# Gated expert rows are added into the output by an accumulating scatter, and the mixing stage goes

**Profiler page.** How to read it: one execution, slowest core, us unless ns; L and a number is a source line. 1 busy time by engine, 2 the same in 40 slices (tenths; PEclk the granted TensorE clock), 3 DMA queues, 4 the chain that set the end, 5 groups by cost and what they waited for, 6 DMA issues and landing times. The chain is left out here.

```text
span 1776.7 us, 28841 instructions
## 1 busy us (share of the span) xinstructions
PE 1453.4 (82%) x9972; PEld 753.3 (42%) x9973; DVE 1191.6 (67%) x1711; ACT 843.3 (47%) x1708; POOL 553.2 (31%) x387
## 2 busy tenths in 40 slices
PE   5984999999999999997576888752599999999950
PEld 3550222222222222222333444432488888888840
DVE  5656899999999999990464676326555555555526
ACT  2321887888888888885134334410122222322210
POOL 1005999999600000000222222010143333333310
PEclk8995999999999999998768777555699999999985
DMA  3646664554421112002545555327412221121239
GB/s 113 222 181 179 143 167 131 169 184 138 131 74 44 31 31 79 1 2 75 133 88 156 147 156 127 132 86 280 161 60 59 60 59 57 54 59 55 60 98 309
DMA packets 141094, 199.52 MB, mean 112 GB/s; under 512 B 24792, under 2 KB 102873, under 8 KB 139467
## 3 DMA queue, kind: packets, MB, share of 16 engines
q1 hardware_dynamic: 119563, 140.13, 27.3%
q0 software_dynamic: 17216, 54.02, 9.5%
q10 hardware_dynamic: 4224, 4.19, 0.7%
HBM read 118.76 MB, written 78.80 MB: 111 GB/s over the span
## 5 line engine op out<-in xcount | busy, mean ns | idle before, releaser
L1092 DVE TENSOR_REDUCE sa_half_maxs<-sa_psm 128x2 f32<-128x1024 f32 x512 | 604.3, 1221 | 51.5 <-PE sa_psm L960 43.2
L1076 ACT ACTIVATE sa_p<-sa_pss 128x512 f32<-128x512 f32 x1024 | 533.0, 603 | 92.0 <-PE sa_pss L1003 91.8
L1003 PE MATMUL sa_pss<-sa_q,sa_k 49*128 49x512 f16 x1024 | 312.9, 386 | 8.1 <-DMA sa_q<-sa_max_row 0.4
L1018 PE MATMUL sa_pso<-sa_p,sa_v 128*32 128x512 f32 x2048 | 275.2, 609 | 18.8 <-ACT sa_o L1054 9.4
L960 PE MATMUL sa_psm<-sa_k,sa_q 48*128 48x512 f16 x1024 | 261.7, 396 | 30.3 <-DMA sa_k<-dram_sa_qk_parts 19.0
L2267 ACT ACTIVATE moe_h<-moe_psh,moe_b 128x256 f32<-128x256 f32 x312 | 122.3, 475 | 318.7 <-PE moe_psh L2204 251.6
L1003 PEld LDWEIGHTS sa_pss<-sa_q,sa_k 49*128 49x128 f16 x1024 | 77.7, 94 | 321.6 <-ACT sa_p L1076 265.7
L2165 POOL DMA_INDIRECT dram_expert_outputs<-moe_eo,targets x78 | 93.0, 1193 | 260.4 <-DVE moe_eo L2299 248.2
L2291 DVE CAST moe_h1h<-moe_h 128x2048 f16<-128x2048 f32 x39 | 47.9, 1229 | 186.7 <-ACT moe_h L2267 186.7
L2202 PE MATMUL moe_psh<-moe_hh,w_high 128*128 128x256 f16 x624 | 170.7, 274 | 0.0
L2204 PE MATMUL moe_psh<-moe_hh,w_low 128*128 128x256 f16 x624 | 170.7, 274 | 0.0
(11 more groups left out here) (202 smaller groups left out, 1918.4 us busy)
## 6 DMA issues: line engine op xcount, KB each, us to landing
sa_w_stage<-in_w POOLq DMA_DIRECT2D x32, 512.0 KB, 5.3
dram_sa_v<-qkv_v_sb SPq DMA_DIRECT2D x8, 1024.0 KB, 4.8
dram_sa_qk_parts<-qkv_part SPq DMA_DIRECT2D x16, 512.0 KB, 6.0
sa_v<-dram_sa_v SPq DMA_DIRECT2D x16, 512.0 KB, 5.7
dram_w_high<-sa_w_high POOLq DMA_DIRECT2D x32, 256.0 KB, 2.4
dram_w_low<-sa_w_low POOLq DMA_DIRECT2D x32, 256.0 KB, 3.3
dram_sa_raw<-sa_o SPq DMA_DIRECT2D x4, 2048.0 KB, 9.1
dram_ca_raw<-x_o_sb SPq DMA_DIRECT2D x8, 1024.0 KB, 4.9
```

Of the source, the lines that this page charges most:

```text
L1003: pe.matmul(ps_s[place % SBANKS][:], k_st[u][rows, j0 + j, kt * kp:(kt + 1) * kp], q_st[u][rows, j0 + j, half * HALF:(half + 1) * HALF], s ...
L1018: mm = pe.matmul(ps_o[h * VW:(h + 1) * VW, :], v_st[u][:, kt, v_at:v_at + VW], probs[n % PSLOTS][h][:], start=(kt == 0), stop=(kt == key_t ...
L1076: act.activation(probs[n % PSLOTS][h][:], ps_s[place % SBANKS][:], ACT.Exp, scale=float(DH) ** -0.5).then_inc(read, 1)
L1092: dv.tensor_reduce(half_maxs[U % 2][:, at % 2, :, c], ps_m[z][:], AX_X, ALU.max).then_inc(taken, 1)
```

**Old kernel.**

| | us |
|---|---|
| median of three runs | 1769.06 |
| the profiled execution's own time | 1778.51 |
| its span, first to last instruction | 1776.7 |
| routing, from its first DMA issue to that of the experts | 1211.0 to 1260.4 |
| experts, to the first DMA issue of the mixing stage | 1260.4 to 1721.9 |
| mixing, to the end of the span | 1721.9 to 1776.7 |

**Computes.**

```
q  = LN(x);               x = x + MHA(q, q)          # self-attention, 16 heads
qc = LN(x); kv = LN(ctx); x = x + MHA(qc, kv)        # cross-attention to 77 context tokens
h  = LN(x)
vals, idx = top_k(h @ rw.T + rb, 2)                  # 8 experts, the best two for a token
gates     = softmax(vals)
eo[e]     = gelu(h @ fc1_w[e].T + fc1_b[e]) @ fc2_w[e].T + fc2_b[e]      # 256 -> 1024 -> 256
out       = x + gates[0] * eo[idx[0]] + gates[1] * eo[idx[1]]            # for every token
```

**Patch.** The mixing stage is gone. Cross-attention stores its residual rows straight into `out`. Routing turns the gates into a table in DRAM, one float for each pair of choice and token, and keeps `rows`, which entry of that table a slot has. In the expert loop GpSimd gathers a tile's gates (two indirect DMAs of 128 single floats), VectorE multiplies the tile's result by them, and the scatter adds the rows to `out`. Spare slots get a target beyond the last row and are dropped by a bounds check. As a token's two rows may stand in neighbouring tiles, a scatter first waits until the one before it has landed.

```diff
 def route_phase(...)
+        ident = sb("ident", [P, P]);  gates = sb("gates", [P, TOP, NT]);  gates_turned = sb("gates_turned", [TOP * NT, P])
@@ sync
-                                 (place_no, "place_no"), (spare, "spare")):
+                                 (place_no, "place_no"), (spare, "spare"), (ident, "ident")):
                 ...                                    # the 32 weight loads
+                sp.wait_ge(gates_kept, 1)
+                sp.dma_start(gate_rows.rearrange("(t p) a -> t (p a)", p=P), gates_turned[:]).then_inc(gates_stored, 16)
                 sp.wait_ge(w_loaded, 16 * 4 * E)
+                sp.wait_ge(gates_stored, 16)
@@ scalar
+                act.wait_ge(gates_ready, 2)
+                act.activation(gates_turned[:], ps_gates[:], ACT.Copy).then_inc(gates_kept, 1)
@@ tensor, between the counts and the first of the tables' matmuls
+                pe.wait_ge(gates_ready, 1)
+                pe.transpose(ps_gates[:], gates[:].rearrange("p k t -> p (k t)"), ident[:]).then_inc(gates_ready, 1)
@@ vector
-                dv.wait_ge(consts, 16 * 9)
+                dv.wait_ge(consts, 16 * 10)
-                step(dv.tensor_copy(numbers_i[:], row_to[:]))
-                step(dv.tensor_tensor(target_f[:], row_to[:], spare_to[:], ALU.add))
-                own()
-                step(dv.tensor_scalar(tokens[:], numbers_i[:], N - 1, None, ALU.bitwise_and))
-                step(dv.tensor_copy(targets[:], target_f[:]))
+                step(dv.tensor_copy(rows[:], row_to[:]))
+                step(dv.tensor_copy(spare_i[:], spare_to[:]))
+                own()
+                step(dv.tensor_scalar(tokens[:], rows[:], N - 1, None, ALU.bitwise_and))
+                own()
+                step(dv.tensor_tensor(targets[:], tokens[:], spare_i[:], ALU.bitwise_or))
                 own()
 def expert_phase(...)
@@ gpsimd
+                def gather_gates(t):
+                    u = t % 2
+                    if t >= 2:
+                        pool.wait_ge(eo_ready[u], t // 2)
+                    for j in range(JT):
+                        pool.indirect_dma_start(
+                            out=gate[u][:, j:j + 1], out_offset=None, in_=gate_rows,
+                            in_offset=bass.IndirectOffsetOnAxis(
+                                ap=rows[:, t * JT + j:t * JT + j + 1], axis=0)
+                        ).then_inc(gate_loaded[u], 16)
                 def scatter(t):
                     u = t % 2
                     pool.wait_ge(eo_ready[u], t // 2 + 1)
+                    if t >= 1:
+                        pool.wait_ge(stored[1 - u], 16 * JT * ((t + 1) // 2))
                     for j in range(JT):
                         pool.indirect_dma_start(
-                            out=eo_dram, out_offset=bass.IndirectOffsetOnAxis(
+                            out=out_dram, out_offset=bass.IndirectOffsetOnAxis(
                                 ap=targets[:, t * JT + j:t * JT + j + 1], axis=0),
-                            in_=eo[u][:, j, :], in_offset=None).then_inc(stored[u], 16)
+                            in_=eo[u][:, j, :], in_offset=None, bounds_check=N - 1, oob_is_err=False,
+                            compute_op=ALU.add).then_inc(stored[u], 16)
                 for t in range(T + AHEAD):
                     if t < T:
                         gather(t)
+                    if 0 <= t - AHEAD + 1 < T:
+                        gather_gates(t - AHEAD + 1)
                     if t >= AHEAD:
                         scatter(t - AHEAD)
@@ vector, output(i, u)
                     dv.scalar_tensor_tensor(eo[u][:], ps_e[u][:], 1.0 / W_SCALE,
                                             b2[u][:, None, :].broadcast_to([P, JT, D]),
-                                            ALU.mult, ALU.add).then_inc(eo_ready[u], 1)
+                                            ALU.mult, ALU.add).then_inc(biased[u], 1)
+                    dv.wait_ge(gate_loaded[u], i * 16 * JT + 16 * JT)
+                    dv.wait_ge(biased[u], i + 1)
+                    for j in range(JT):
+                        mm = dv.tensor_scalar(eo[u][:, j, :], eo[u][:, j, :], gate[u][:, j:j + 1], None, ALU.mult)
+                    mm.then_inc(eo_ready[u], 1)
-def combine_phase(nc, x_dram, eo_dram, gates, out_dram):
-    ...
 def build(nc, a, out):
-            cross_phase(nc, a, early, a["x"], raw1, r1, q2, raw2, r2, x2, xhat, logits)
+            cross_phase(nc, a, early, a["x"], raw1, r1, q2, raw2, r2, out, xhat, logits)
-        combine_phase(nc, x2, eo, gates, out)
```

More of the change, by code:

```diff
@@ L1784, in _, with route_phase @@
                     route(t - 4)
-def route_phase(nc, logits, gates, tokens, targets, tile_expert, c_dram, w_cut, w_parts):
+def route_phase(nc, logits, gate_rows, rows, tokens, targets, tile_expert, c_dram, w_cut, w_parts):
     with ExitStack() as ctx:
@@ L1803, in route_phase @@
         TE = [P, NT, E]
+        ident = sb("ident", [P, P])
+        gates = sb("gates", [P, TOP, NT])
+        gates_turned = sb("gates_turned", [TOP * NT, P])
+        gates_ready, gates_kept, gates_stored = sem("gates_ready"), sem("gates_kept"), sem("gates_stored")
+        ps_gates = ctx.enter_context(nc.psum_tensor("route_gates_ps", [TOP * NT, P], F32))
         rev = sb("rev", [P, E])
@@ L1862, in route_phase @@
         tile_part = sb("tile_part", [P, ROWS])
-        number, row_to, spare_to, target_f = (sb(n, [P, ROWS]) for n in ("number", "row_to", "spare_to",
-                                                                          "target_f"))
-        numbers_i = sb("numbers_i", [P, ROWS], I32)
+        number, row_to, spare_to = (sb(n, [P, ROWS]) for n in ("number", "row_to", "spare_to"))
+        spare_i = sb("spare_i", [P, ROWS], I32)
         ps_ids = ctx.enter_context(nc.psum_tensor("route_ids", [P, 512], F32))
@@ L1956, in _ @@
                 own()
-                step(dv.tensor_tensor(gates[:, 1, :], gates[:, 0, :], gap_exp[:], ALU.mult))
+                dv.tensor_tensor(gates[:, 1, :], gates[:, 0, :], gap_exp[:], ALU.mult).then_inc(gates_ready, 1)
                 dv.wait_ge(counted, 1)
@@ L2078, in expert_phase @@
         eo = two("eo", [P, JT, D])
+        gate = two("gate", [P, JT])
+        gate_loaded = sems("gate_loaded")
+        biased = sems("biased")
         ps_x = ps("psx", [P, DC, ST])
@@ L2314, in _ @@
                 pairs(dv, body)
-def combine_phase(nc, x_dram, eo_dram, gates, out_dram):
[L2319 to L2359, removed]
-                        dv.wait_ge(loaded[z], 16 * 3 * (b // DEPTH + 1))
-                        if b >= DEPTH:
-                            dv.wait_ge(stored[z], 16 * (b // DEPTH))
-                    dv.scalar_tensor_tensor(half[:, t % 2, :], first[z][:, j, :], gates[:, 0, t:t + 1],
-                                            x_sb[z][:, j, :], ALU.mult, ALU.add).then_inc(half_ready, 1)
-                    dv.wait_ge(half_ready, t + 1)
-                    dv.scalar_tensor_tensor(out_sb[z][:, j, :], second[z][:, j, :], gates[:, 1, t:t + 1],
-                                            half[:, t % 2, :], ALU.mult, ALU.add).then_inc(mixed, 1)
@@ L2400, in build @@
     with ExitStack() as ctx:
-        gates = ctx.enter_context(nc.sbuf_tensor("gates", [P, TOP, NT], F32))
+        rows = ctx.enter_context(nc.sbuf_tensor("rows", [P, ROWS], I32))
         tile_expert = ctx.enter_context(nc.sbuf_tensor("tile_expert", [1, SLOT_TILES], I32))
@@ L2413, in build @@
                        for part in ("high", "low")] for w in (1, 2))
-            route_phase(nc, logits, gates, tokens, targets, tile_expert, a, w_cut, (w1, w2))
-            expert_phase(nc, xhat, tokens, targets, eo, tile_expert, (w1, w2), a["b1"], a["b2"],
+            route_phase(nc, logits, gate_rows, rows, tokens, targets, tile_expert, a, w_cut, (w1, w2))
+            expert_phase(nc, xhat, rows, tokens, targets, gate_rows, out, tile_expert, (w1, w2), a["b1"], a["b2"],
                          a["moe_ln_g"], a["moe_ln_b"], ident)
-        combine_phase(nc, x2, eo, gates, out)
 def laid_out(inputs):
```

5 lines of the change are left out of this document (2 added, 3 removed).

**After the run.** Run time went down by 1.8%.

The changed kernel takes 1739.74 us (median of 4 runs, 1736.58 to 1740.23), the kernel before 1768.82 in the same comparison: a ratio of 0.9822, 95% interval 0.9804 to 0.9839. A second comparison gave 1731.34 against 1768.82, 0.9785 (0.9767 to 0.9803). So it is faster by 29.1 to 37.5 us, inside the range of 1712 to 1755, but 11 to 19 us short of the 48 that were forecast.

The account below looks back on a forecast made before the run. Matmuls on TensorE bound the expert stage; the mixing stage, without matmuls, lay wholly on the path. -54.8 + 0.9 + 3 + 2.6 = -48.3 from 1769.06 gave 1720.8 us, range 1712 to 1755.

Parts of the forecast that it names:

- Mixing removed: At the kernel's end: removing the mixing stage, with nothing else running under it, saves its whole 54.8 us.
- Routing: In the routing stage: one more constant, another VectorE round and the gates' store make it 0.9 us longer.
- The multiplications: In the expert loop: two VectorE multiplications take 0.8 us a tile, covered by idle time, but `output` ends 0.8 later.
- Adding scatter: In the expert loop on GpSimd: each scatter with an add takes 0.4 us more than a plain one.
- Its landing: After an adding scatter's issue: its data land 1.0 us later than a plain scatter's.
- The wait for the scatter before: In GpSimd's queue in the expert loop: earlier scatters have 8 us to land, so the wait costs nothing.
- Gate gathers at nothing: In the expert loop: two more GpSimd issues, 2.6 us a tile, fit in 6.62 us of idle time and cost nothing.
- Sum in the loop: Over the expert loop: 1.6 us of delay a tile stops TensorE only in the tightest tiles, 3 us in all.
- The room: Slack a tile before TensorE's `turn` needs the gathered rows: 1.6, 1.2 and 3.6 us in three tiles, about 2.1 mean.
- The end: After the last `output`: 0.8 us for multiplications, 0.8 for two scatters, 1.0 for their landing, 2.6 in all.
- Held gate gathers: Rival in the expert loop: VectorE holds the gate gathers, about 0.4 us a tile, 15 us, some 1735; chance 0.14.
- Slower than before: Rival in the expert loop: gathered rows queue behind adding scatters and land late in every tile, 1818 us; chance 0.14.

Follow-up runs that it names:

- e4: The kernel before without its mixing stage, residual rows stored in the output tensor: 1713.53 us, against 1768.44 for the kernel before in that comparison.
- e6: The changed kernel without the two multiplications, the gates still gathered and waited for: 1723.96 us.
- e1: The changed kernel without the gate gathers, VectorE multiplying by a constant 0.5 instead: 1724.17 us.
- e9: The changed kernel with one more wait, holding the first gate gathers until the first tile's activations are done: 1732.0 us (1723 to 1738).
- e7: The changed kernel with a tile's two gate gathers issued ahead of its row gather instead of behind it: 1851.86 us.
- e2: The changed kernel with plain overwriting scatters into the same rows instead of adding ones: 1806.25 us.
- e10: e2 with GpSimd filling a scratch tile after each scatter: 50 us faster than e2; its profiled run, the slowest of five, took 1767.92 us.

**Why the prediction was right, and where not.**

- *Mixing removed, -54.8*: right, -54.9 (e4).
- *Routing +0.9*: right, 49.4 to 50.4.
- *The multiplications, 0.8 a tile, hidden but for `output`'s end*: right in size (0.73). That this later end matters is shown by e6: without it the loop is 5.0 to 8.9 us shorter.
- *Adding scatter +0.4 each*: mis-sized, +0.6 (1.63 and 1.58 against 1.00), though on the path the two cost only 0.70 more, since one of the plain ones had been held to 1.51. That the time of an issue goes with the number of indices held for gathers (0.95 us undisturbed for 128 gates of 4 bytes as for 128 rows of 1 KB), but not for the add. *Its landing +1.0*: 0.8 in the loop, but not on the path, and nothing in the last tile.
- *The wait for the scatter before, at nothing*: right; no scatter of the changed kernel waits for a landing. But the sum has no term for the bounds check, with which the first scatter starts 0.55 us later in each tile.
- *Gate gathers at nothing*: this step failed at the start, where no idle time was looked up: eight issues in a row cost 5.2 us (e1, e9). In the loop they are held, 1.61 us on the mean, and fill the queue, but they are not shown to lengthen the path (e1).
- *Sum in the loop, 1.6 us of delay, +3*: this step failed too. The delay was 2.95 us and the loop 7.0 to 10.9 longer. The room was read rightly; the bounds check (0.55) was missing, and that a later row gather would itself fall under the cast (0.97) was not seen, although the rule was at hand. It was weighed for the gate gathers alone. Late scatters that come at fixed places, which nothing before could show, make 3.6 to 7.5 us of it.
- *The end, +2.6*: 2.4, in part by luck: the 1.0 of landing counted there did not come, and 0.5 of later start and 0.4 of dearer scatters, not counted, did.
- *Held gate gathers, 1735, with a chance of 0.14*: both times lie in its band of 1727 to 1740, but not by its path. It added the held gathers to the delay of each tile; what was lost was 5.2 us at the start, and in the loop a path that e1 finds as long without them. That the number fits is luck.
- *The range, 1712 to 1755*, held the result because it was wide enough for two rivals, neither of which came as told. Of the prediction's own signs, the scatters' and the multiplications' times came; `turn` waits for rows in half of the tiles, not in few, and TensorE is busy for 95% of the loop, not for over 97.
- *Slower than before, rows late in every tile*: not here, but e7 shows how near it lies: 3.5 us more on the path, and 1852.

**What to carry to other kernels.**

Before adding to a queue, follow the whole chain to the next user and count what is left of its room: every step of it, with what a new call brings besides its data (0.55 us here) and what a small delay moves under another engine's long instruction (0.97). When the room nears nothing, a single step that is late by 1.0 us costs 1.6 to 5.9. A full queue is no proof that the work in it is what costs: take that work out and see whether the waits go. And check the stage's start apart from its steady state, since there the same instructions come without the pauses that space them.

**What the runs showed of the hardware that was not expected.**

- A gather that GpSimd begins under the large cast or subtraction of VectorE ends 0.8 to 0.9 us after that instruction (all 61 of them from 1300 to 1700 us in the changed kernel), whatever it moves: 4-byte gates (1.5 to 2.0 us in the rows shown) as well as 1 KB rows (1.9 to 2.8).
- An adding scatter of 128 rows takes GpSimd 1.6 us against 1.0, and its data end 1.9 us after that against 1.1 (e2). Its data go in 128 pieces of 1024 bytes, those of a plain one in 32 of 4096.
- A tile's first scatter with a bounds check starts 0.83 us after VectorE's result where GpSimd is idle, one without 0.28.
- A close series of indirect DMAs of GpSimd delays the starts of TensorE and ScalarE, by 41 and 90 us in e2's loop; 0.8 to 1.0 us of other work after each scatter takes nearly all of that away (none and 6.1 us in e10).
